# First layer's routed experts: each lot's weights by an indexed transfer from HBM instead of a VectorE copy from an SBUF table

**Profile.** How to read it: one execution, slowest core, us unless ns; L and a number is a source line. 1 busy time by engine, 2 the same in 40 slices (tenths; PEclk the granted TensorE clock), 3 DMA queues, 4 the chain that set the end, 5 groups by cost and what they waited for, 6 DMA issues and landing times. The chain is left out here.

```text
span 1235.8 us, 25531 instructions
## 1 busy us (share of the span) xinstructions
PE 1110.2 (90%) x9245; PEld 795.8 (64%) x9245; DVE 883.9 (72%) x2668; ACT 644.0 (52%) x1069; POOL 734.2 (59%) x899
## 2 busy tenths in 40 slices
PE   3953999999999988999999999999779899899994
PEld 2651555555555547988998886777556676677773
DVE  8997788888888745666666665888674488874442
ACT  4840777777777763444444444565433355543330
POOL 3304778878877863555655552433448477728886
PEclk9965999999999998999999999999989999999997
DMA  9905000000000012222222213213249212265543
GB/s 323 358 0 186 24 24 26 26 28 28 28 28 26 26 37 58 70 63 71 71 66 68 72 49 115 65 56 87 85 144 303 57 56 65 74 231 72 71 55 30
DMA packets 96840, 102.65 MB, mean 83 GB/s; under 512 B 12700, under 2 KB 84572, under 8 KB 96588
## 3 DMA queue, kind: packets, MB, share of 16 engines
q1 hardware_dynamic: 76080, 73.95, 19.4%
q0 software_dynamic: 19680, 26.04, 9.2%
q10 hardware_dynamic: 956, 1.04, 0.3%
HBM read 54.97 MB, written 46.02 MB: 82 GB/s over the span
## 5 line engine op out<-in xcount | busy, mean ns | idle before, releaser
L863 ACT ACTIVATE probs<-ps 128x1024 f32<-128x1024 f32 x256 | 254.4, 1024 | 112.5 <-PE ps L772 109.3
L1065 POOL DMA_INDIRECT slots<-rowbuf,slots x192 | 206.4, 1075 | 59.3 <-issue 37.4
L1186 POOL DMA_INDIRECT y<-slot_y,where x135 | 149.8, 1110 | 134.0 <-DVE slot_y L1167 109.8
L1256 ACT ACTIVATE slot_h<-ps,own 128x256 f32<-128x256 f32 x300 | 115.3, 450 | 148.6 <-PE ps L1219 148.5
L789 PE MATMUL ps<-probs,vext 128*32 128x256 f32 x2048 | 138.8, 389 | 3.1 <-issue 3.1
L1219 PE MATMUL ps<-slot_x,own 128*128 128x256 f32 x600 | 134.0, 367 | 8.0 <-DVE slot_x L1155 7.9
L1567 PE MATMUL ps<-xT,packs 128*128 128x512 f32 x256 | 123.5, 623 | 11.2 <-ACT h L1739 11.2
L1231 PEld LDWEIGHTS ps<-own,slot_h 128*128 128x128 f32 x1080 | 131.1, 192 | 3.0
L1231 PE MATMUL ps<-own,slot_h 128*128 128x128 f32 x1080 | 132.6, 275 | 0.0
L1739 ACT ACTIVATE h<-ps,packs 128x512 f32<-128x512 f32 x128 | 85.7, 685 | 89.4 <-PE ps L1567 86.9
L1219 PEld LDWEIGHTS ps<-slot_x,own 128*128 128x128 f32 x600 | 102.2, 193 | 24.7 <-DVE slot_x L1155 15.1
(11 more groups left out here) (320 smaller groups left out, 2218.0 us busy)
## 6 DMA issues: line engine op xcount, KB each, us to landing
toeplitz<-conv_kernel SPq DMA_DIRECT2D x16, 1024.0 KB, 7.7
slots<-blank SPq DMA_DIRECT2D x25, 528.0 KB, 15.5
routed<-y SPq DMA_DIRECT2D x32, 256.0 KB, 3.0
slot_rows<-slots SPq DMA_DIRECT2D x60, 132.0 KB, 2.1
packs<-in_experts SPq DMA_DIRECT2D x1, 4624.0 KB, 14.2
packs<-in_experts SPq DMA_DIRECT2D x8, 578.0 KB, 6.7
xT<-slots SPq DMA_DIRECT2D x16, 264.0 KB
stream<-in_x SPq DMA_DIRECT2D x8, 512.0 KB, 8.6
```

Source lines behind the costliest of these rows:

```text
L863: act.activation(probs[:, p % 4, :, :, :].rearrange("p j k t -> p j (k t)"), ps[:, 2 * (p % 2):2 * (p % 2) + 2, :], ACT.Exp, scale=DK ** - ...
L1065: return pool.indirect_dma_start(m["slot_dram"][layer], bass.IndirectOffsetOnAxis(ap=where, axis=0), m["rowbuf"][:, tile, :], None)
L1186: pool.indirect_dma_start(m["y_dram"][layer], bass.IndirectOffsetOnAxis(ap=where[:, j, h:h + 1], axis=0), y[:, j, h, :], None).then_inc(se ...
L1256: ins = act.activation(hidden[:, j % 2, k, 0:n], ps[:, 2 * (j % 2) + k // 2, (k % 2) * n:(k % 2) * n + n], act_func, bias=own[:, j, P_BIAS ...
```

**Old kernel.**

| what | before |
|---|---|
| median of three runs | 1236.45 us (1236.35 to 1238.95) |
| span of the profiled execution | 1235.8 us |
| TensorE matmul busy in the span | 1110.2 us (90%) |
| VectorE busy | 883.9 us (72%) |
| ScalarE busy | 644.0 us (52%) |
| GpSimd busy | 734.2 us (59%) |
| mean DMA rate over the span | 83 GB/s |
| TensorE matmul busy from 550 to 600 us | 48.69 of 50 us |
| VectorE busy from 550 to 600 us | 34.66 of 50 us |
| granted TensorE clock from 550 to 600 us | 1.00 |
| DMA rate from 550 to 600 us | 68 GB/s |

**Reference program.**

```python
logits = relu(xf @ Wr1 + br1) @ Wr2 + br2
tg, ti = top_k(softmax(logits), 2)
tg = softmax(tg / 2)
out = silu(xf @ Ws1 + bs1) @ Ws2 + bs2          # shared expert
for e in range(8):                              # routed experts
    h = silu(xf @ We1[e] + be1[e]) @ We2[e] + be2[e]
    out = out + sum(tg * (ti == e), -1)[:, None] * h
```

**Change tried.** In `grouped`, the VectorE step `get_own` and its semaphore go, and so does the load of `packs` at the start of the attention stage. SyncE instead loads the lot's expert number into a register and issues a transfer of that expert's 578 KB from HBM into `own`; from the fifth lot on it first waits until the lot four earlier has been multiplied by its second weights and has had its bias added. The row loads keep their waits, and are issued two lots ahead, between the weight loads. TensorE's first multiplication waits for the transfer instead of the copy.

```diff
@@ attention, block.sync
-            sp.dma_start(m["packs"][:, :, :], a["experts0"][:, 0:E, :]).then_inc(m["packs_loaded"], 16)
             sp.dma_start(m["pack0"][:, :], a["experts0"][:, E, :]).then_inc(m["pack0_loaded"], 16)
@@ grouped, block.sync
-            sp.dma_start(nwb[:, :], a["nwb"]).then_inc(sem["loaded"], 16)
-            for t in range(STEPS):
+            def load_own(t):
+                j = t % UNROLL
+                if t >= UNROLL:
+                    sp.wait_ge(sem["downed"], t + 1)
+                    sp.wait_ge(sem["biased"], t - UNROLL + 1)
+                e = sp.value_load(m["table_int"][0:1, lot_of(t):lot_of(t) + 1], min_val=0, max_val=E - 1)
+                sp.dma_start(own[:, j, :], a[f"experts{layer}"][:, bass.ds(e, 1), :].rearrange("p e n -> p (e n)"))\
+                    .then_inc(sem[f"own{j}"], 16)
+
+            def load_rows(t):
                 j = t % UNROLL
                 lot = lot_of(t)
                 sp.wait_ge(sem["turned"], t + 1)
                 sp.wait_ge(sem["weight_ready"], t + 1)
...
+            sp.dma_start(nwb[:, :], a["nwb"]).then_inc(sem["loaded"], 16)
+            for t in range(2):
+                load_rows(t)
+            for t in range(STEPS):
+                load_own(t)
+                if t + 2 < STEPS:
+                    load_rows(t + 2)
@@ grouped, block.vector
-            def get_own(t, j):
-                dve.wait_ge(sem["downed"], t + 1)
-                e = dve.value_load(m["table_int"][0:1, lot_of(t):lot_of(t) + 1], min_val=0, max_val=E - 1)
-                dve.tensor_copy(own[:, j, :], packs[:, bass.ds(e, 1), :].rearrange("p e n -> p (e n)"))\
-                    .then_inc(sem["own_ready"], 1)
...
-            dve.wait_ge(m["packs_loaded"], 16 * (layer + 1))
-            staggered([(get_own, 0), (take_x, 0), (put_y, 2), (weigh, 0)])
+            staggered([(take_x, 0), (put_y, 2), (weigh, 0)])
@@ grouped, block.tensor, make_hidden
                 pe.wait_ge(sem["x_ready"], t + 3)
-                pe.wait_ge(sem["own_ready"], t + 1)
+                pe.wait_ge(sem[f"own{j}"], 16 * (t // UNROLL + 1))
```

More of the change, by code:

```diff
@@ L181, in build @@
             m[name] = ctx.enter_context(nc.semaphore(name))
-        m["packs_loaded"] = ctx.enter_context(nc.semaphore("packs_loaded"))
         m["pack0_loaded"] = ctx.enter_context(nc.semaphore("pack0_loaded"))
@@ L1079, in sb @@
             return ctx.enter_context(nc.sbuf_tensor(f"{name}_{layer}", shape, dt))
-        packs = m["packs"]
         own = sb("own", [P, UNROLL, PACK])
@@ L1091, in grouped @@
         sem, block = ctx.enter_context(stage(nc, f"r{layer}_",
-            ["loaded", "own_ready", "turned", "x_ready", "upped", "hidden_ready", "downed",
+            ["loaded", "turned", "x_ready", "upped", "hidden_ready", "downed",
                 "first_ready", "picked", "weight_ready", "biased", "y_ready", "y_seen", "y_free",
                 "lead_upped", "lead_hidden"]
-               + [f"rows{j}" for j in range(UNROLL)] + [f"sent{j}" for j in range(UNROLL)]))
+               + [f"rows{j}" for j in range(UNROLL)] + [f"own{j}" for j in range(UNROLL)] + [f"sent{j}" for j in range(UNROLL)]))
         slots = m["slot_dram"][layer][0:WHOLE * LOT, :].rearrange("(t p j) d -> p t (j d)", p=P, j=HALVES)
```

**After the run.** Run time went down by 0.86%.

The changed kernel takes 1228.18 us (median of four runs, 1226.7 to 1229.8), beside 1237.7 us for the kernel before in the same comparison. The ratio is 0.9914 with a 95% interval of 0.9893 to 0.9935: 9.5 us faster, within the predicted range.

A forecast was written before the change was run, and what follows sets the result against it. TensorE was taken to set the pace of the routed experts, hardly waiting except for x. From 1236.4 us, less 7.9 for those waits, plus 2.5 for the first lot's weights, came about 1231 us, range 1226 to 1243.

The forecast's parts named there:

- The wait for x: Routed experts: TensorE's wait for VectorE's copy of x, 7.9 us in 27 waits, expected to go almost entirely.
- The term of 7.9 us: Routed experts: gain of 7.9 us, TensorE's idle time in 27 waits for VectorE's copy of x.
- the rest of VectorE's relief: Routed experts: of about 1.35 us of VectorE time freed per lot, what exceeds the 7.9 us saves nothing.
- The term of 2.5 us for the first lot's weights: Start of routed experts: first weights no longer come from a table in place, so TensorE starts some 2.5 us later.
- The transfer chain of 5.7 us: Each lot's weights: bias addition 0.5, index and issue 1, landing 4.2 us; fits before first use, 6.9 us at the tightest.
- The rival: Routed experts: weights land after 6.7 us, TensorE waits 0.2 to 0.5 us in most lots; about 1250 us; slower: chance 0.23.

**Why the prediction was right, and which terms it sized wrongly.**

**The main cause.** The kernel became faster because VectorE no longer copies 1156 columns for each lot. VectorE does one lot's bias addition, token weights, weight copy and x copy in a row; with the copy and its index load in it (about 0.77 and 0.65 us), x came late to TensorE after short iterations, in 28 places of the stage. This is shown from both sides. With the weights still loaded by transfers, but VectorE copying again into memory that nobody reads, the kernel went from 0.9914 of the old time to 1.0047. With the old table, no transfer, and copies cut to 4 columns from the fifth lot on (most of the weights left out), it went to 0.9891, with an interval from 0.9875 to 0.9908.

**The wait for x would go almost entirely: right.** On the matrix row, the idle time before TensorE's multiplications, it fell from 27 waits to one. TensorE then takes 16.82 us for five lots, after which the order of whole and half lots repeats, instead of mostly 17.87.

**The term of 7.9 us for it: too small by almost half.** The prediction took the idle time of the matrix row and put the rest of VectorE's relief off the path. Undisturbed, the gain is 14.5 us: 13 fives of lots, those behind the stage's first five steps, took 233.2 us before and would take 218.7 at 16.82 each; with more buffers for weights and scatters they did take 218.8. A wait with 0.25 us of idle time lengthened the way from transposition to first multiplication from 0.21 to 0.63 us, and that multiplication by 0.10. The weight-load row, the idle time before TensorE's weight loads, has 15.1 us for these waits; it was the better measure and stood next to the one that was used. The Trainium skill ("Perfetto Trace Analysis", section "Identifying the Most-Contended Engine") says that matmul busy time is not a good measure of how close TensorE is to its limit, because pipelined instructions look smaller in the trace, and names weight-load busy time instead. The trace agrees that the weight-load row is the better guide (7.9 us idle on the matrix row, 15.1 on the weight-load row, 14.5 in the stage), but here the matrix row showed too little idle time, as its instructions looked larger and not smaller: a transposition is drawn at 0.38 us where the multiplication behind it can start after 0.21.

**The term of 2.5 us for the first lot's weights: right in kind, too small.** The first five steps took 22.15 us instead of 18.51, 3.64 more. The wait itself was near the estimate: the first multiplication came 2.6 us later behind the first transposition than before the change (3.82 and 1.20 us). The other 1.0 us went in the steps right behind it, where TensorE ran at a granted clock of 0.55 from 475 to 480 us and had 1.00 before the change; the prediction had no term for the clock. With the first four lots' weights loaded during attention, both were gone and the first five steps took 18.48 us.

**The transfer chain of 5.7 us fits: right for most lots, not for all.** Here is one that did not fit, in the changed kernel's timeline; the first row is the bias addition that frees the buffer, the second the transfer, the last its first use:

```profile
676.38 0.42 DVE L1167 TENSOR_TENSOR slot_y<-ps,own 128x256 f32<-128x256 f32 x1 [1.87 <-PE ps L1235]
...
677.60 0.34 SPq L1105 DMA_DIRECT2D own<-in_experts  x1
...
681.84 0.38 PE L1213 MATMUL ps<-cst,slot_rows 128*128 128x128 f32 x2
...
682.90 1.97 PE L1223 MATMUL ps<-slot_x,own 128*128 128x256 f32 x8 [0.68 <-issue]
```

The prediction's chain, from the freeing of a buffer through the transfer to the use of its weights, was estimated at 5.7 us. Here it took 6.5 us, of which 5.3 from the transfer's issue to the use of its weights, where 4.2 had been estimated. The room for it had also shrunk: two short iterations and a transposition were estimated at 6.9 us, and here they take 5.9 (676.11 to 681.84 between transpositions, and 0.21), because the waits for x that had stretched them were gone. The stalls of the stage, on TensorE's rows most of them for weights, cost about 3.3 us behind the first five steps, and the prediction had nothing for them.

**What was not foreseen at all: scatters.** With 232 instead of 65 GB/s of DMA traffic, the results' scatters finish later. GpSimd's waits for them went from 0.9 to 25.3 us, VectorE's from 0.7 to 11.2; with the short copies and no transfers, where TensorE is nearly as quick, they stayed at 0.6 and 1.1. On TensorE's rows of the changed kernel this is second to the late weights (1.0 us in one wait for x, 2.7 in four for weights). With five weight buffers, no stall for weights was left, but scatters held VectorE for 24.5 us and TensorE stalled as long as ever (the 65 lots took 223.4 us); with eight scatter buffers alone it stalled for weights (221.8); with both, not at all (218.8). The Trainium skill ("DMA: Bandwidth & Descriptors", section "Issuing engines are not separate DMA queues") says that transfers of all issuing engines run on the same 16 DMA engines and interleave; these waits fit that.

**The sum.** Predicted: 7.9 - 2.5 = 5.4 us. In the profiled stage: 14.5 - 3.6 - 3.3 + 0.3 (the last lots) = 7.9 us; by the medians the gain is 9.5 us, with an interval from 8 to 13. So one term was too small on the gaining side, and two on the losing side partly hid it; that the forecast came so near is in part luck. The rival, weights late in most lots and about 1250 us, did not happen: TensorE stalled late in about five lots of 75.

**What stays open.** With both sets of buffers, the stage was 4 us shorter than in the changed kernel, but the kernel's ratio stayed at 0.9912 (0.989 to 0.9935). In the profiled execution the stage began 2.6 us later and what follows it took 3.5 us longer. Why is not known; among the other seven profiles the stage's start varies by 4.9 us and what follows it by 2.3. So it is shown that the late weights and scatters lengthen the stage, and not that removing them makes the kernel faster.

**What to carry to other kernels.**

When one engine feeds TensorE a small tile per step, count all that this engine does between two tiles against TensorE's shortest step, not its mean one; and price a late tile by the time between the two starts around it, disturbed and undisturbed, not by the idle time of the matrix row. When waits go, steps become shorter, and what had just enough room, such as a transfer issued two steps ahead, can become late. A transfer that replaced a copy cost here at the first use, which nothing overlapped, and delayed other transfers whose buffers were few: check how many steps ahead each one is issued.

**What the runs showed of the hardware.**

VectorE's copies slowed GpSimd's scatter instructions. The group of the scatters on the page of the profile (count, busy us, mean ns, idle us and releaser) in the kernel before, the changed one, the one with VectorE copying again, and the one with short copies:

```profile
L1186 POOL DMA_INDIRECT y<-slot_y,where x135 | 149.8, 1110 | 134.0 <-DVE slot_y L1167 109.8
```

```profile
L1190 POOL DMA_INDIRECT y<-slot_y,where x135 | 129.2, 957 | 146.9 <-DVE slot_y L1172 101.3
```

```profile
L1201 POOL DMA_INDIRECT y<-slot_y,where x135 | 150.5, 1115 | 139.1 <-DVE slot_y L1182 107.2
```

```profile
L1187 POOL DMA_INDIRECT y<-slot_y,where x135 | 129.6, 960 | 143.6 <-DVE slot_y L1168 119.5
```

The mean falls by 150 ns where the 128x1156 copies are gone and is back where they are back, whether weights are transferred or not. In the kernel before this did not hold TensorE up through VectorE, which waited 0.7 us in all for GpSimd in the stage. The Trainium skill ("DMA: Bandwidth & Descriptors", section "SWDGE vs HWDGE vs iDMA") says that VectorE, in its 2-port mode, locks GpSimd out of the SBUF state that descriptor generation writes; the four rows agree in direction, and no run here shows which mode the copies ran in.

TensorE's granted clock was 0.50 from 470 to 475 us of the changed kernel, in which it was busy for 1.77 us, and 0.55 from 475 to 480, in which it was busy throughout; in the five microseconds behind these it was 1.00. In the kernel before it was 0.63 and then 1.00 in the first two of these windows. The late first weights thus cost more than the time waited for them: 3.6 us for a wait of 2.6.
